# RMS norm sums as two fp32r products, and GpSimd's sum of squares moved ahead of two subtractions

### What does this kernel compute?

```python
def _rmsnorm(x):
    return x * jax.lax.rsqrt(jnp.mean(x * x, axis=-1, keepdims=True) + EPS)
def _ada_rmsnorm(x, t, gamma_w, beta_w):
    return gamma * _rmsnorm(x) + beta          # gamma, beta: (t @ w.T)[:, None, :]
x = x + a_alpha * _attention(_ada_rmsnorm(x, t, attn_gamma_w, attn_beta_w), W_q, W_k, W_v, W_o)
return x + f_alpha * _swiglu(_ada_rmsnorm(x, t, ffn_gamma_w, ffn_beta_w), gate_w, hidden_w, out_w, out_b)
```

### What was edited?

From chain `j` = 3 on (11 of 14 chains), ScalarE copies GpSimd's sum to an fp32r tile, VectorE forms the remainder in place, and TensorE multiplies both with an fp32r copy of the matrix instead of the fp32 sum. `ns_hi` and `ns_lo` lie over free or spent memory. VectorE does this at the head of a joint half step, behind `leave_ff` and ahead of `maxima`. In joint half steps GpSimd does `norm_sum` before both `rest` calls instead of between them.

```diff
+                ns_hi, ns_lo = over(raw_b, "ns_hi", [P, T], F32R, 6144), over(norm0.y0, "ns_lo", [P, T], F32R)
+                nsh_ready, nsl_ready = sem("n_sh"), sem("n_sl")
...
+                mean1r = over(hsd, "mean1r", [P, P], F32R)
...
+                UNSPLIT = chain_of_unit[FF_LAG] + 1
...
                         def fill(u, j, j_next):
 
+                            if u == 2:
+                                pool.wait_ge(gen_psum, GSTEPS)
+                                nc.gpsimd.tensor_copy(mean1r[:], mean1[:]).then_inc(const_ready, 1)
...
-                            if now:
-                                rest(u, 0)
                             if j_next is not None:
                                 norm_sum(j_next)
                             if now:
+                                rest(u, 0)
                                 rest(u, 1)
...
+                        def sum_high(j):
+
+                            act.wait_ge(n_sum, j + 1)
+                            nc.scalar.activation(ns_hi[:], n_y0[:], ACT.Copy).then_inc(nsh_ready, 1)
...
                             if now:
                                 weights(u, 1)
+                            if j_next is not None:
+                                sum_high(j_next)
...
+                        def sum_low(j):
+
+                            dve.wait_ge(nsh_ready, j - UNSPLIT + 1)
+                            nc.vector.tensor_tensor(ns_lo[:], n_y0[:], ns_hi[:].bitcast(F32), ALU.subtract).then_inc(nsl_ready, 1)
...
                             if ff_part(u - 1):
                                 leave_ff(*ff_part(u - 1))
+                            if j is not None and j >= UNSPLIT:
+                                sum_low(j)
                             if now and u > FF_LAG:
                                 maxima(u, 0)
...
-                            nc.tensor.matmul(r0[:], mean1[:], n_y0[:], start=True, stop=True).then_inc(n_ms, 1)
+                            if j < UNSPLIT:
+                                nc.tensor.matmul(r0[:], mean1[:], n_y0[:], start=True, stop=True).then_inc(n_ms, 1)
+                            else:
+                                pe.wait_ge(const_ready, 15)
+                                pe.wait_ge(nsl_ready, j - UNSPLIT + 1)
+                                nc.tensor.matmul(r0[:], mean1r[:], ns_hi[:], start=True, stop=False)
+                                nc.tensor.matmul(r0[:], mean1r[:], ns_lo[:], start=False, stop=True).then_inc(n_ms, 1)
```

### Where does the old version spend its time?

One profiled execution on the slowest core, in us unless ns is written; L12 is line 12 of the kernel. 1 busy time (PEld: TensorE's weight loads), 2 busy tenths in 40 slices (PEclk: granted clock), 3 DMA queues, 4 the chain that ended last, 5 costly groups with the idle time before them and its releaser, 6 DMA issues. The chain is left out here.

```text
span 969.0 us, 22044 instructions
## 1 busy us (share of the span) xinstructions
PE 866.7 (89%) x9085; PEld 657.9 (68%) x9106; DVE 692.9 (72%) x797; ACT 506.7 (52%) x704; POOL 456.3 (47%) x303
## 2 busy tenths in 40 slices
PE   4889999999999887664999999999999988999994
PEld 3656666666666546653787787788778867877782
DVE  6576696776968986864788878888888654465457
ACT  4434343443454446554677766677764652544442
POOL 1351231221213622755766787766786473362231
PEclk9989999999999998776999999999999999999998
DMA  9413334233333234010000000000000006756631
GB/s 298 136 46 111 109 106 132 88 110 109 119 111 121 89 124 163 13 18 7 13 7 9 14 13 13 13 3 12 13 14 13 13 1 145 161 124 149 159 70 66
DMA packets 59788, 73.47 MB, mean 76 GB/s; under 512 B 20720, under 2 KB 45296, under 8 KB 59120
## 3 DMA queue, kind: packets, MB, share of 16 engines
q1 hardware_dynamic: 59696, 72.15, 26.6%
HBM read 46.57 MB, written 21.36 MB: 70 GB/s over the span
## 5 line engine op out<-in xcount | busy, mean ns | idle before, releaser
L389 PE MATMUL bank<-norm_hi,ff_hi 128*128 128x512 f32 x256 | 110.7, 432 | 11.7 <-DVE f_h L1438 10.8
L888 ACT ACTIVATE g<-bank 128x512 f32<-128x512 f32 x64 | 38.3, 598 | 153.1 <-PE bank L391 153.0
L391 PE MATMUL bank<-norm_hi,ff_lo 128*128 128x512 f32 x256 | 100.9, 394 | 0.0
L390 PE MATMUL bank<-norm_lo,ff_hi 128*128 128x512 f32 x256 | 100.8, 394 | 0.0
L1214 DVE TENSOR_TENSOR h<-bank,g 128x512 f32<-128x512 f32 x64 | 44.2, 690 | 76.5 <-PE bank L391 76.2
L758 POOL TENSOR_TENSOR pT_lo<-pr,pT_hi 128x1024 bf16<-128x1024 f32 x32 | 78.6, 2460 | 26.5 <-ACT pT_hi L997 26.5
L391 PE MATMUL bank<-norm_hi,k_lo 128*128 128x512 f32 (+1 forms) x256 | 88.4, 345 | 0.0
L1438 DVE TENSOR_TENSOR f_h<-bank,f_g 128x512 f32<-128x512 f32 x64 | 43.8, 685 | 56.5 <-PE bank L391 53.4
L1443 DVE TENSOR_TENSOR f_lo<-f_h,f_hi 128x512 fp32r<-128x512 f32 x64 | 71.5, 1117 | 12.2 <-ACT f_hi L1019 12.1
L389 PEld LDWEIGHTS bank<-norm_hi,ff_hi 128*128 128x128 f32 x256 | 48.7, 190 | 28.4 <-DVE f_h L1438 15.8
L389 PE MATMUL bank<-norm_hi,k_hi 128*128 128x512 f32 x128 | 62.4, 488 | 4.8 <-DVE up_lo L401 2.4
(11 more groups left out here) (229 smaller groups left out, 2616.6 us busy)
## 6 DMA issues: line engine op xcount, KB each, us to landing
raw_a<-in_genW SPq DMA_DIRECT2D x64, 256.0 KB
generated<-raw_b SPq DMA_DIRECT2D x32, 512.0 KB, 3.0
wd<-generated SPq DMA_DIRECT2D x16, 512.0 KB, 5.4
wu<-generated SPq DMA_DIRECT2D x16, 512.0 KB, 7.0
x<-in_xT SPq DMA_DIRECT2D x8, 512.0 KB, 13.5
vB<-vT SPq DMA_DIRECT2D x64, 64.0 KB, 2.2
out_T<-o SPq DMA_DIRECT2D x16, 256.0 KB, 2.3
raw_a<-in_upT SPq DMA_DIRECT2D x4, 512.0 KB, 8.0
```

The lines of the kernel that those rows point to most:

```text
L389: nc.tensor.matmul(out_, w_hi, hi, start=start, stop=False)
L390: nc.tensor.matmul(out_, w_hi, lo, start=False, stop=False)
L391: return nc.tensor.matmul(out_, w_lo, hi, start=False, stop=stop)
L888: nc.scalar.activation(g[:, m % 2], bank[2 * (m % 2)][:], ACT.Gelu).then_inc(g_ready, 1)
```

### How fast was the old version?

| | |
|---|---|
| median of 3 runs | 971.56 us (968.04 to 974.23) |
| profiled execution | 970.54 us, span 969.0 us |
| TensorE matmul busy | 866.7 us (89%) |
| VectorE busy | 692.9 us (72%) |
| ScalarE busy | 506.7 us (52%) |
| GpSimd busy | 456.3 us (47%) |
| fp32 `mean` products of the norm chains | 28 records, median 644 ns, from 380.6 to 821.5 us |
| starts of neighbouring fp32r 128x512 products, 627 to 629 us | 0.23 us apart |
| same place of two joint half steps: scores of `u` start | 624.88 and 653.98 us |

### Faster or slower?

Change in run time: +0.74%.

The changed kernel took 978.73 us (median of 8 runs, 973.54 to 981.93), the kernel before 971.06 us in the same comparison: ratio 1.0074, 95% interval 1.0043 to 1.0104. Some 7 us were lost.

The account below looks back on a forecast made before the run. VectorE was taken to bound the stretch from maxima to gated product, TensorE the rest. Ten half steps lose 6 us, the last chain about 1 us: +7 us on 971.56, less a shorter mean's gain elsewhere, 977.5 us; range 968 to 983 us.

Parts of the forecast that it names:

- TensorE's saving: At the mean and first gate product: some 0.5 us a chain removed, falling into TensorE's wait for VectorE's gated product.
- the half steps with scores: Ten joint half steps: VectorE's maxima and gate product 0.8 us later, some 0.6 us lost each after small recoveries, 6 us.
- the last chain: Last norm chain, in a half step with no scores to hide the remainder: loses about 1 us.
- What bounds the half step: VectorE works without idling from maxima (626.11 us) to gated product (638.02 us) and bounds that stretch; TensorE bounds the rest.
- The size of the subtraction: VectorE's remainder after the feed-forward output: taken as 1.3 us, between 0.68 us and 1.80 us beside GpSimd; 0.42 us fills idling.
- What GpSimd's order is worth: GpSimd's sum in joint half steps: no longer ends the mean's 0.29 us wait; GpSimd's rests end about where they did.
- The way to no loss: Remainder in 0.68 us, hidden but for 0.2 us; later waits absorb that, TensorE nets 0.25 us a half step: 969 us.

### Why the prediction of 977.5 us came out, and which of its steps did not hold

The main cause of the loss is VectorE's subtraction that forms the remainder, for which TensorE's mean waits. With the subtraction alone left out and all else as changed, the kernel took 963.97 us, 0.5% less than before; with it the ratio is 1.0074, and 1.0096 when measured again. That is 12 to 14 us for eleven instructions of 1.1 to 1.3 us and what waits for them.

- **The whole.** 977.5 us was forecast and 978.73 us measured. That the subtraction and the wait for it would outweigh TensorE's saving was right. That the number came out so close is in part luck: the half steps with scores lost half of what was forecast and the last chain a good deal more.
- **What bounds the half step: the step that did not hold.** The forecast was that VectorE's stretch without a gap, from the row maxima to the gated product that TensorE then waits for, sets the pace, so that a delay of its start reaches the gate product. The traces show slack in it. In one half step of the kernel before VectorE ran through it in 11.27 instead of 12.40 us behind the scores, and the half step lasted 29.01 instead of 29.09 us. With only GpSimd's sum moved ahead, the maxima stood 1.23 us behind the scores as before, and the gate product still came 0.36 us earlier. What it keeps is its distance to the mean: 11.82 us in the kernel before, 11.83 us with the sum moved alone, 11.38 and 11.41 us in the changed kernel, and 11.38 us with the subtraction left out. In the traces the work passes between them through ScalarE's root and GpSimd's Newton products, and `f_lo`, a subtraction of the feed-forward within VectorE's stretch, waits out the product that it meets there: 1.80 us in the kernel before, 1.55 us in the changed one, 0.68 us where it met none. TensorE waited for the gated product twice a half step by the forecast; in the half step that it is read from it waits once.
- **TensorE's saving was said to fall into that wait.** It does not: of the 0.5 us forecast a chain, 0.4 us shows between the mean and the gate product (11.38 or 11.41 instead of 11.82 us). The loss is the mean's later start, 1.97 or 2.26 us behind the scores instead of 1.32 us; less the saving that leaves the 0.2 and 0.5 us that a half step loses in turn.
- **The loss of the half steps with scores, forecast 0.6 us each and 6 us for ten.** Measured 3.0 us over a stretch with nine of the ten, and 3.2 to 3.6 us in three more profiled executions with the same chains split. The maxima did come 0.5 or 0.8 us later in turn, but not the gate product. With the subtraction kept but waited for by no mean that stretch took 289.08 us, without it 284.87 us, with it and the wait 292.90 us or more. So the later maxima are worth 4.2 us once the mean does not wait, felt at the first gated product of each half step, and the wait of the means adds 3.8 to 4.4 us.
- **The size of the subtraction.** 1.3 us was taken; the median is 1.33 us, and 1.1 us in every other half step.
- **What GpSimd's order is worth.** It was only credited with ending the wait of 0.29 us, and GpSimd's bf16 remainders of the softmax weights were said to end about where they did; they end 3.8 us behind the scores instead of 3.4 us. Alone the order took the stretch from 289.89 to 286.57 us, and the median to 0.9984 of before, 1.6 us. The products in fp32r with ScalarE's copy took another 1.7 us off the stretch. So 5.0 us was saved there, and 8.0 us or more taken back.
- **The last chain, forecast at about 1 us.** This is the term that was mis-sized most. With this chain alone back in fp32 the kernel took 974.77 us, ratio 1.0050 where all eleven split gave 1.0074 and 1.0096: 2.3 to 4.5 us, the lower of which lies within the noise. In the profiled executions it was 6.2 and 6.7 us. The mean waited 2.14 us for the subtraction, the granted clock behind it was 0.52, and the adapter and gate products that follow took 9.4 us instead of 5.2 us. The prediction had the wait and not the clock. With two unused fp32 products put into the wait the mean came as late, the clock stayed at 1.00 and the stretch took 5.2 us again. That kernel's timed median was 977.69 us, not clearly below the changed kernel's, so 4.2 us is shown for profiled executions and not for the median.
- **The way to no loss** that was named, a subtraction of 0.68 us hidden in VectorE's idle 0.42 us, did not come: an instruction of GpSimd was under way each time, a remainder of the softmax weights in the ten half steps with scores and an add in the last.

Left open: what the low clock is worth in the timed median, and why four products of the last norm, at the very end, ran at a granted clock of 0.54 in some kernels and 1.00 in others, 1.4 us in a profiled execution.

### What carries over to other kernels?

Before an operation moves work off a busy engine, look at what the helper engine does at that moment, and at what then waits for it. Here TensorE gained 0.4 us a chain, and its product had to wait for a subtraction of 1.1 to 1.3 us that VectorE could not start earlier. An engine without a gap need not set the pace: one of its instructions may be long only because it waits for another engine, and then it takes up a delay ahead of it. Measure the distance from each candidate to the late instruction in several kernels; the one that stays the same is likely the one that it follows. Look separately at the instance with nothing in front to hide the wait: one chain of eleven made a third or more of the loss. And try each part of a change alone: GpSimd's new order was worth 0.16%, and was hidden under the split's loss.

### What did the runs show of the hardware?

- **An instruction of VectorE with two inputs in SBUF waits out the GpSimd instruction under way.** `f_lo`, 128x512, takes 0.68 us alone. In the changed kernel it starts at 636.26 us and takes 1.55 us, to 637.81 us; GpSimd's product had begun at 635.97 us and taken 1.29 us, to 637.26 us, 0.55 us earlier. In the kernel before it started at 633.43 us, 0.03 us behind a GpSimd product, and took 1.80 us, again to 0.55 us behind that product's end. With an earlier mean it started at 633.20 us, where GpSimd's first of two products from 631.93 us ends by the same 1.30 us, and took 0.68 us. And who waits can turn on very little: at 575.03 us, 0.01 us behind the start of GpSimd's product, it took 0.68 us and GpSimd's product 1.84 us; starts so close do not tell the order. The Trainium skill, "SBUF — State Buffer", section "Who interferes with whom", says that a VectorE instruction with two SBUF inputs contends with a GpSimd instruction that reads SBUF, and that the order of issue decides who blocks. The traces agree: one of the two comes out at its own time and the other is the longer one, by 0.9 to 1.1 us for `f_lo` and 0.55 us for GpSimd's product.
- **TensorE's clock after a wait.** In both profiled executions of the changed kernel the granted clock was 0.52 to 0.56 in a window of 10 us behind an idling of 2.13 to 2.14 us. In the kernel with that wait filled but for 0.33 us it was 1.00. The Trainium skill, "TensorE: Matmul & The Clock Gate", section "What's actually happening", has the clock set by how busy the engine has been of late; the three traces fit that. The idling just ahead is not all that counts: the kernel before has an idling of 1.77 us at 804 to 806 us and runs at the lower level from 807.6 us on for a while, and with the last chain in fp32 the same idling of 1.77 us has no fall of the clock behind it.
